# Two-layer state-space and expert block: new chunks, row spreads by DMA, norms with tokens on partitions, new orders

## What was changed

The chunks become 256, 512 and 256 tokens, which gives 48 ticks. B is written to memory once for each chunk and comes back row by row, each row broadcast to 128 partitions by a DMA into one of four slots. Norms are made with tokens on partitions: the centring matmul has the tokens as its stationary side, ScalarE squares with a sum along the row, GpSimd takes the power, the row is scaled by its own factor, and a transpose brings the features back to the partitions. The convolution weights come from a matmul with diagonal matrices; weights arrive in more and smaller transfers. The experts' ranks are laid out so that each partition belongs to one expert, and the gates, written out to 128 columns, are transposed once. The last addition of the recurrence is done by a second matmul. Each engine follows a written list of its own, with PSUM banks named in it (P is TensorE, A ScalarE, V VectorE, G GpSimd, D the DMA queue; c and ys are a tick's spread of C and its sum, sc and da its scan and decay, cen and tr a norm's centring and transpose, h1 and h2 the MLP's hidden layers).

```diff
--- before
+++ after
...
-CHUNKS = [(0, 512), (512, 512)]
...
+CHUNKS = [(0, 256), (256, 512), (768, 256)]
...
-RESTS = [(0, 0, 256), (0, 256, 256), (1, 512, 256), (1, 768, 256)]
-LANES = 2
+REST = 256
+RESTS = [(c, t0 + k) for c, (t0, n) in enumerate(CHUNKS) for k in range(0, n, REST)]
...
-RING = 6
-SPREADS = 3
-PRODS = 2
-B_AHEAD, DBU_AHEAD, DA_AHEAD = 3, 2, 1
...
+PRODS = 3
+SLOTS = 4
...
+ORDERS = {
+    "P": """
+icen.0@5 modp@6 wcf.1@7 wcf.0@6 itr.0@5 dtf.1@7 conv.0.1@5 conv.0.0@6 z.0.0@5 bc.0@6 icen.1@5 mod2@7 c.0
+outf@6 dtf.0@5 itr.1@7 icen.2@6 dt.0.0@5 dt.0.1@7 conv.1.1@6 conv.1.0@7 y0.0 z.1.0@5 z.1.1@6 ys.0 c.1 dt.1.0@5
+ys.1 c.2 dt.1.1@7 bc.1@5 ys.2 c.3 itr.2@7 ys.3 c.4 ys.4 c.5 ys.5 c.6 conv.2.1@5 ys.6 c.7 conv.2.0@7 ys.7 c.8
+z.2.0@6 ys.8 c.9 ys.9 c.10 ys.10 c.11 dt.2.0@5 ys.11 c.12 dt.2.1@6 bc.2@7 ys.12 c.13 ys.13 c.14 ys.14 c.15
+ys.15 y0.1 turn.0@5 cen.0.0@5 c.16 ys.16 tr.0.0@5 c.17 ys.17 c.18 cen.0.1@5 ys.18 c.19 ys.19 c.20 tr.0.1@5
+gate.0.0@5 gate.0.1@6 gate.0.3@7 ys.20 c.21 up.0.3@5 up.0.1@7 up.0.0@6 ys.21 up.0.2@5 gate.0.2@6 c.22 ys.22
+c.23 h1.0.1@5 h1.0.0@6 h1.0.2@7 c.24 ys.23 h1.0.3@5 c.25 ys.24 h2.0.0@5 c.26 h2.0.1@6 ys.25 c.27 ys.26
+h2.0.2@5 c.28 h2.0.3@6 ys.27 c.29 ys.28 down.0@5 c.30 ys.29 c.31 ys.30 cen.0.2@5 ys.31 c.32 turn.1@6 turn.2@7
...
+h1.2.1@6 c.43 ys.42 h2.1.3@5 c.44 ys.43 h2.1.1@7 h2.1.0@6 c.45 ys.44 h2.1.2@5 c.46 ys.45 h1.2.3@3 c.47 ys.46
+down.1@5 ys.47 ao.0@6 cen.1.2@5 turn.3@7 h1.2.0@6 cen.3.0@7 tr.1.2@5 h1.2.2@6 cen.1.3@5 cen.0.4@3 tr.3.0@6
+h2.2.0@7 cen.3.1@6 h2.2.1@5 h2.2.2@7 tr.3.1@5 h2.2.3@6 gate.3.3@5 gate.3.0@7 gate.3.1@6 gate.3.2@3 up.3.0@0
+up.3.2@1 up.3.3@5 up.3.1@3 tr.1.3@6 tr.0.4@1 down.2@7 h1.3.1@5 h1.3.2@6 h1.3.0@7 h1.3.3@5 cen.2.2@6 lg.0@7
+h2.3.2@5 h2.3.1@7 h2.3.3@5 h2.3.0@6 tr.2.2@5 gts.1@7 down.3@6 cen.2.3@5 e1.0.1@7 cen.3.2@6 e1.0.0@3 sw.0@7
+ao.1@0 tr.2.3@5 tr.3.2@6 gts.2@5 cen.3.3@6 cen.1.4@7 cb.0@3 tr.3.3@5 gts.3@5 tr.1.4@6 ao.2@5 e1.1.1@6
...
+""",
...
+"""
+}
...
-                sp.dma_start(x_in[:, 0:n], x[:, 0:n]).then_inc(ld["x0"], 16)
-                sp.dma_start(W1[:], w1s).then_inc(ld["w1"], 16)
-                sp.dma_start(W2[:], w2s).then_inc(ld["w2"], 16)
-                sp.dma_start(wm[:, 2 * P:], wmod[:, 2 * P:]).then_inc(ld["wmod1"], 16)
...
+                sp.dma_start(wnat, w_nat).then_inc(ld["w_nat"], 16)
+                sp.dma_start(wm[:, 0:2 * P], wmod[:, 0:2 * P]).then_inc(ld["wm0"], 16)
+                sp.dma_start(PREP, prep).then_inc(ld["prep"], 16)
+                sp.dma_start(wz[:], w_z).then_inc(ld["w_z"], 16)
+                sp.dma_start(OUTS, outs).then_inc(ld["outs"], 16)
...
+                sp.dma_start(wm[:, 2 * P:], wmod[:, 2 * P:]).then_inc(ld["wm1"], 16)
+                sp.dma_start(W12[:], w12).then_inc(ld["w12"], 16)
+                sp.dma_start(H1[:], wh1).then_inc(ld["h1"], 16)
+                sp.dma_start(H2[:], wh2).then_inc(ld["h2"], 16)
...
+                    if kind == "bout":
+                        c = step[1]
+                        sp.wait_ge(*done("bcf", c))
+                        sp.dma_start(cut(b_rows, c), cut(bcf[0:NS, :], c)).then_inc(b_rows_out[c], 16)
+                    elif kind == "b":
+                        k = step[1]
+                        c, n, t0, T = TICKS[k]
+                        sp.wait_ge(b_rows_out[c], 16)
+                        if k >= SLOTS:
+                            sp.wait_ge(*done("dbu", k - SLOTS))
+                        sp.dma_start(b_sb[:, k % SLOTS, 0:T], b_rows[n:n + 1, t0:t0 + T].to_broadcast([P, T])).then_inc(
+                            b_full[k % SLOTS], 16)
...
-                        if g + B_AHEAD >= 1:
-                            pe.wait_ge(s["b_spread"], g + B_AHEAD)
-                        nc.tensor.matmul(b_all[:, 0:T], sel_bc[:, n, :], bc3[:, t0:t0 + T], start=True,
-                                         stop=True).then_inc(s["b_full"], 1)
...
-                        nc.scalar.activation(b_sb[:, k % SPREADS, 0:T], b_all[:, 0:T], ACT.Copy).then_inc(
-                            s["b_spread"], 1)
...
+                    elif kind == "wcf":
+                        pe.wait_ge(ld["w_nat"], 16)
+                        pe.wait_ge(*done("cdiag", i))
+                        last = nc.tensor.matmul(take(step), wnat[:, i * P:(i + 1) * P],
+                                                cdiag[:, i].rearrange("p k c -> p (k c)"), start=True, stop=True)
...
-                        rows = w1("conv_row").rearrange("p (k c) -> p k c", k=TAPS)[:, :, d * P:(d + 1) * P]
-                        nc.gpsimd.tensor_tensor(w_conv[:, :, d * P:(d + 1) * P], rows, w1("w_in", P, d * P)[:, None, :]
-                                                .to_broadcast([P, TAPS, P]), ALU.mult).then_inc(s["w_conv"], 1)
...
+                        for j in range(NB):
+                            t = t0 + j * P
+                            pairs = {0: [(yg[:, k, t:t + P], woutc[:, k, :]) for k in range(ND)] + [(h_at(t, P), centre)],
+                                     3: [(hc[:, t:t + P], woutc[:, ND, :])]}.get(i, [(xr[:, t:t + P], centre)])
+                            last = several(o[:, j * P:(j + 1) * P], pairs)
+                    elif kind == "tr":
+                        pe.wait_ge(*done("nrm", r, i))
+                        o = take(step)
+                        for j in range(NB):
+                            last = nc.tensor.transpose(o[:, j * P:(j + 1) * P], xn[:, t0 + j * P:t0 + (j + 1) * P], ident)
...
+                    elif kind == "ao":
+                        pe.wait_ge(*done("hm", r))
+                        last = several(take(step)[:, 0:REST], [(w("b_out"), own(b2, r)), (w("b_out"), own(rec, r))])
...
+                        o = take(step)
+                        for k in range(2):
+                            last = several(o[:, k * REST:(k + 1) * REST], [(w("e1", P, (2 * i + k) * P), own(hc, r))])
+                    elif kind == "sw":
+                        pe.wait_ge(*done("wt", r))
+                        o = take(step)
+                        for j in range(NB):
+                            last = nc.tensor.transpose(o[:, j * P:(j + 1) * P],
+                                                       wt[:, t0 // P + j].rearrange("p e i -> p (e i)"), ident)
+                    elif kind == "cb":
+                        for k in range(2):
+                            pe.wait_ge(*done("we", r, k))
+                        last = several(take(step)[:, 0:REST], [(w("e2", P, k * P), own(eg, r)[:, k]) for k in range(NM)])
...
+                def squares(o, place, tile, n):
+                    for j in range(n):
+                        last = nc.scalar.activation(xn[:, (tile + j) * P:(tile + j + 1) * P], o[:, j * P:(j + 1) * P],
+                                                    ACT.Square, bias=v("root_eps"),
+                                                    accum_out=ssq[:, place, tile + j:tile + j + 1])
+                    return last
+
+                def normed(o, place, tile, n):
+                    for j in range(n):
+                        last = nc.scalar.activation(xn[:, (tile + j) * P:(tile + j + 1) * P], o[:, j * P:(j + 1) * P],
+                                                    ACT.Copy, scale=root[:, place, tile + j:tile + j + 1])
+                    return last
...
+                    elif kind == "dbu":
+                        c, n, t0, T = TICKS[k]
+                        pool.wait_ge(*done("du", c))
+                        pool.wait_ge(b_full[k % SLOTS], 16 * (k // SLOTS + 1))
+                        if k >= RING:
+                            pool.wait_ge(*done("prod", k - RING))
+                            if k - RING + NS < NS * NC:
+                                pool.wait_ge(*done("car", k - RING + NS))
+                        last = nc.gpsimd.tensor_tensor(state[:, k % RING, :, 0:T], du[:, :, t0:t0 + T],
+                                                       b_sb[:, k % SLOTS, None, 0:T].to_broadcast([P, ND, T]), ALU.mult)
...
+                def normed(o, place, tiles, n):
+                    return nc.vector.tensor_tensor(
+                        xn[:, tiles.start * P:tiles.stop * P].rearrange("p (j d) -> p j d", d=P),
+                        o[:, 0:n * P].rearrange("p (j d) -> p j d", d=P),
+                        root[:, place, tiles, None].to_broadcast([P, n, P]), ALU.mult)
...
+                        for j in range(tiles.start, tiles.stop):
+                            last = nc.vector.scalar_tensor_tensor(
+                                out=wt[:, j], in0=oh[:, 3, j, :, None].to_broadcast([P, EXPERTS, SHARE]),
+                                scalar=gap[:, j, 1:2], in1=oh[:, 2, j, :, None].to_broadcast([P, EXPERTS, SHARE]),
+                                op0=ALU.mult, op1=ALU.add)
+                    elif kind == "we":
+                        dve.wait_ge(*done("sw", r))
+                        dve.wait_ge(*done("eg", r, i))
```

(264 more changed lines are left out.)

1357 lines of the change are left out of this document (637 added, 720 removed), and 65 rows, old and new, of tables (BEFORE, BEHIND).

## The computation

```python
# layer 0: selective scan, DI = 256 inner channels, 16 states
h = layernorm(x) * (1 + ca) + sa
xs, z = split(h @ W_in.T);  u = silu(causal_conv4(xs) + conv_b)
d_in, B, C = split(u @ W_x.T);  delta = softplus(d_in @ W_dt.T + b_dt)
state[n] = state[n] * exp(delta * A[n]) + delta * u * B[n]     # over tokens, n = 0..15
y = sum_n(state[n] * C[n]) + u * D
x += ga * layernorm((y * silu(z)) @ W_out.T + h, ln_g, ln_b)
h = layernorm(x) * (1 + cb) + sb                               # layer 0: MLP, hidden 512
t = silu(h @ w1) * (h @ w2);  t = gelu(t @ h1);  t = gelu(t @ h2);  x += gb * (t @ w3)
h = layernorm(x) * (1 + ca1) + sa1                             # layer 1: gated recurrence
xp = layernorm(h @ W_in1.T, l_g, l_b);  alpha, beta = sigmoid(xp @ W_gate.T + b)
x += ga1 * (chunked_recurrence(tanh(eig) * alpha, beta * xp) @ W_out1.T)
h = layernorm(x) * (1 + cb1) + sb1                             # layer 1: 8 experts of rank 64, top 2
x += gb1 * 2 * sum_top2(softmax_gate[e] * (gelu(h @ W1[e].T) @ W2[e].T))
```

## Where the time went without the edit

| | |
|---|---|
| median of 3 runs | 312.88 us (312.78, 312.88 and 313.74) |
| profiled execution, from first to last instruction of its slowest core | 311.3 us (8 cores: 308.9 to 311.3) |
| TensorE busy | 258.2 us, 83% |
| VectorE busy | 195.9 us, 63% |
| ScalarE busy | 164.2 us, 53% |
| GpSimd busy | 101.3 us, 33% |
| mean granted TensorE clock, 8 cores | 0.840 to 0.856 |

### One profiled run, no edit

How to read it: one execution, slowest core, us unless ns; L and a number is a source line. 1 busy time by engine, 2 the same in 40 slices (tenths; PEclk the granted TensorE clock), 3 DMA queues, 4 the chain that set the end, 5 groups by cost and what they waited for, 6 DMA issues and landing times.

```text
span 311.3 us, 3643 instructions; the slowest of 8 cores (308.9 to 311.3 us)
## 1 busy us (share of the span) xinstructions
PE 258.2 (83%) x1146; PEld 192.6 (62%) x1146; DVE 195.9 (63%) x347; ACT 164.2 (53%) x299; POOL 101.3 (33%) x85
## 2 busy tenths in 40 slices
PE   2799652988664879868869899999999998877996
PEld 1644422744343546655646788888888887755674
DVE  2110699779899999998998950123310166778464
ACT  1115845488785565745688345357653335625330
POOL 0400084546567576664664100010010034110000
PEclk9999755799955555985899999999999999859569
DMA  7990000000000000000000000000000000000001
GB/s 178 300 359 18 2 0 0 2 0 0 2 0 0 1 0 2 1 1 0 2 0 0 0 2 0 2 0 1 2 1 0 2 0 0 2 0 18 0 17 36
DMA packets 1890, 7.41 MB, mean 24 GB/s; under 512 B 336, under 2 KB 1104, under 8 KB 1744
## 3 DMA queue, kind: packets, MB, share of 16 engines
q1 hardware_dynamic: 1584, 7.01, 7.2%
q10 hardware_dynamic: 288, 0.17, 0.2%
HBM read 6.65 MB, written 0.52 MB: 23 GB/s over the span
## 4 chain that ended last, share of the span: by engine, by line
PE 43%; DVE 16%; issue 4%; ACT 3%; POOL 1%; DVEq 0%; ACTq 0%; POOLq 0%
PE bank L524 9%; PE da L524 7%; DVE state L942 5%; PE c_all L524 5%; DVE prod L952 5%; PE bank L519 4%; PE y L513 3%; PE da L519 3%; PE b_all L524 3%; PE c_all L495 2%; PE b_all L519 1%; PE bank L538 1%; PE c_all L519 1%; POOL state L846 1%; ACT da L689 1%
## 5 line engine op out<-in xcount | busy, mean ns | idle before, releaser
L846 POOL TENSOR_TENSOR state<-du,b_sb 128x1024 f32<-128x1024 f32 x32 | 75.4, 2360 | 72.7 <-ACT b_sb L698 46.5
L689 ACT ACTIVATE da<-delta,neg_a 128x512 f32<-128x512 f32 x64 | 44.0, 690 | 37.4 <-DVE state L942 37.2
L513 PE MATMUL y<-C,prod 128*128 128x128 f32 x256 | 44.7, 333 | 0.0
L513 PEld LDWEIGHTS y<-C,prod 128*128 128x128 f32 x256 | 40.0, 175 | 5.3 <-issue 3.6
L864 POOL TENSOR_TENSOR rstd<-var,minus_half 128x2 f32<-128x2 f32 x20 | 14.7, 739 | 83.4 <-DVE var L1015 83.4
L942 DVE TENSOR_TENSOR_SCAN state<-da,carry,state 128x512 f32<-128x512 f32 x32 | 39.7, 1268 | 0.0
L942 DVE TENSOR_TENSOR_SCAN state<-da,state 128x512 f32<-128x512 f32 x32 | 37.6, 1207 | 3.2 <-ACT da L689 1.7
L952 DVE TENSOR_TENSOR prod<-state,c_all 128x1024 f32<-128x1024 f32 x32 | 38.4, 1199 | 1.5 <-issue 1.3
L495 PE MATMUL c_all<-bc,sel_bc 96*128 96x512 bf16 x32 | 15.5, 483 | 20.5 <-DVE prod L952 20.2
L487 PE MATMUL b_all<-bc,sel_bc 96*128 96x512 bf16 x32 | 16.5, 514 | 9.3 <-ACT b_sb L698 7.6
L495 PEld LDWEIGHTS c_all<-bc,sel_bc 96*128 96x128 bf16 x32 | 3.2, 101 | 32.7 <-issue 32.6
(11 more groups left out here) (261 smaller groups left out, 483.2 us busy)
## 6 DMA issues: line engine op xcount, KB each, us to landing
W<-in_w SPq DMA_DIRECT2D x1, 3524.0 KB, 21.6
W<-in_w SPq DMA_DIRECT2D x1, 768.0 KB, 7.6
W<-in_w SPq DMA_DIRECT2D x1, 736.0 KB, 9.9
h<-in_wmod SPq DMA_DIRECT2D x1, 640.0 KB, 11.4
x_in<-in_x SPq DMA_DIRECT2D x2, 256.0 KB, 8.3
out<-x_in SPq DMA_DIRECT2D x4, 128.0 KB, 1.8
C<-in_consts SPq DMA_DIRECT2D x1, 152.5 KB, 2.7
h<-in_wmod ACTq DMA_DIRECT2D x1, 128.0 KB, 4.7
```

The costliest lines, as they stand in the source:

```text
L513: last = nc.tensor.matmul(y_of(j, d), prod[:, (g - 1) % PRODS, d, j * P:(j + 1) * P], ident, start=False, is_transpose=True, stop=(n == NS ...
L689: nc.scalar.activation(da[d][:, 0:T], delta[:, d, t0:t0 + T], ACT.Exp, scale=neg_a[:, d * NS + n:d * NS + n + 1]).then_inc(s["da"], 1)
L846: nc.gpsimd.tensor_tensor(state[:, k % RING, :, 0:T], du[:, :, t0:t0 + T], b_sb[:, k % SPREADS, None, 0:T].to_broadcast([P, ND, T]), ALU.m ...
```

## A guess before measuring

The prediction took three stages in a row, each with its own limit: the head, scans paced by VectorE, and a tail cleared by TensorE. They summed as 30 + 142 + 85 = 257 us, with a range of 242 to 275.

## Measured

Faster: a run takes 13.7% less time than it did.

The changed kernel takes 269.92 us (median of 5 runs, the fastest 269.71), beside 313.21 us for the kernel before on the same chips: a ratio of 0.8625 with a 95% interval of 0.86 to 0.8649, so 43 us less.

A forecast was written before the change was run, and what follows sets the result against it.

The forecast's parts named there:

- the main step, TensorE's tail work moved into room among the scans: Scans and tail: freed room takes the first two rests' whole MLP and 16 matmuls of the third; 56 matmuls, 21 us.
- the first scan at 30 us, 17 earlier: Head: half-length first chunk, smaller weight transfers and a shorter norm, against B's trip through memory, start the scans at 30 us.
- The scans, forecast 142 us: Scans: 122 us of ticks plus some 20 us of other VectorE work and waits, ending near 172 us instead of 180.
- 3.7 us a full tick and 1.95 us a half one: Scans: VectorE's two scans and a product per tick; 32 half and 16 full ticks give 122 us.
- 20 us on top for its other work and waits: Scans: some 20 us of other VectorE work and waits, added to 122 us of ticks.
- The tail, forecast 85 us: Behind the last scan: the tail falls from 131 to 85 us through moved matmuls, short records gone and interleaved chains.
- 56 matmuls are 21 us: Tail: 56 MLP matmuls moved among the scans are 112 records at 0.19 us each, saving 21 us.
- About 80 short records: Tail: variance and selection matmuls, about 80 short records, and steps of the first rest's attention give 20 us more.
- The 5 us for better interleaved last chains: Tail: orders that interleave the last chains save some 5 us.
- The forecast's way to a slower kernel: Scans: 48 B broadcasts at 5 us pace them, TensorE clocks lower; scans 210 us, kernel 325 us; chance of slower 0.05.

## Afterwards

### Why the prediction came out as it did

The head is the time up to the first scan, the tail what lies behind the last one; a tick is one state's scans, and a rest is the work behind the scans for 256 tokens.

**The main cause** of the 43 us is a tail that is 53 us shorter, and the largest part of it shown by one run is where TensorE's work stands. With only the MLP steps of the second and third rest that stood among the scans (60 matmuls, 23 us of TensorE's work at full clock) moved behind the last tick, the kernel took 295.66 us instead of 269.92, by the ratios to the kernel before 25 us more. The work was the same 206 us; on the slowest core TensorE idled for 15 us more, and its lower clock cost 10 us more. The scans gave back only 4 us, so that work had been running in gaps that cost nearly nothing. The rest of the gain is work that is gone, the head and the clock. Putting the one-column products of the norms and the experts' selections back took 11.5 us (a single run); putting back what the row spreads of B had cost TensorE and ScalarE took 5 us; a head longer by 7.2 us took 7.3 us. Order, norms and spreads put back together took 35 us, 7 less than one by one. The head, which the change had made 10 us shorter in the median of the cores, was not run together with the others; the sum of 35 and 7 to 10 us comes near 43, but it doesn't show that the parts add up. With the three put back TensorE's work and idle time were within 2 us of the kernel before, and what was still missing was the clock: 20 us lost to it instead of 34.

**The total.** The forecast was 257 us with 242 to 275, and 269.92 was measured. Its direction holds, and so does the main step, TensorE's tail work moved into room among the scans. But it was 13 us low: 8 us in the head, 10 in the scans, 2 that lie outside the profiled span (267.9 us), less 7 in the tail, all on the slowest core. That the tail's error ran against the others is luck.

**The head, forecast 30 us, was 38.0 us** on the slowest core (median 35.8). The step "the first scan at 30 us, 17 earlier" had no chain behind it. The saving was 9 us on the slowest core and 10 in the median.

**The scans, forecast 142 us, lasted 152 us** on the slowest core (median 151). This is the step that failed: VectorE was said to pace them at 3.7 us a full tick and 1.95 us a half one, 122 us in all, with 20 us on top for its other work and waits. The 122 us are what its scans and products took (61.3, 20.1 and 40.9 us); its other work took about 6, but it waited some 25 us. Its busy time is little changed (125 us before in the scans' stretch, 128 after), but it is busy 84% of it, where it had been 94%. The first chunk's 16 half ticks took 36 us instead of 31, the 16 full ones 68 instead of 59, the last 16 half ones 49 instead of 31. The largest single wait is 16.4 us of VectorE's product for the spread row of C, which stands in TensorE's in-order queue (us in total, times, longest):

```profile
DVE prod L1030 <- PE bank L544: 16.4, 14, 3.6
```

Why that row comes late isn't settled. With the MLP among the scans taken out they got 4 us shorter, so it can be part of it and not the whole. It is not ScalarE's table loads: there are 33 against 14 before, 27 of them, 34.6 us, during the scans, and a kernel without the switches (so with other values, the functions left out) took 269.04 us with scans of 149 us. The waits form a ring: GpSimd's next input of a scan waits for an old product, the product for TensorE's row, the row for the product before it. Deeper buffers weren't tried.

The Trainium skill, "ScalarE: Activation LUTs", section "What ACT_TABLE_LOAD costs", puts a table load at about 1283 ns, and each switch at twice that with the drain behind it. The trace agrees on the load (1283 ns, 33 times). It shows no drain beside it: one load starts at 102.45 us, 0.02 us behind the end of the activation before it, and the next activation starts at 103.74 us. And with the switches left out the kernel took 0.9 us less in all, so here, off the limiting chain, not even the loads cost more than that.

**The tail, forecast 85 us, was 78 us.** The step "56 matmuls are 21 us" was the right mechanism: 60 matmuls put behind the scans gave 23 us of work and 28 us of tail, since TensorE's clock was also down, at 0.69 for the tail's first 13 us on the slowest core. "About 80 short records" of variance and selection work, with the first rest's steps, were put at 20 us; the norms and selections alone measured 11.5 us, 6 of it in the tail in the median of the cores. In all, TensorE's tail work at full clock fell from 113 to 70 us, close to the 41 us that these two steps add up to. The 5 us for better interleaved last chains didn't show: TensorE's idle time in the tail went from 9 to 8 us. Not forecast was the clock, which had added 9.5 us to the tail before and added nothing after: its last part ran at 0.77 before and at 1.00 after. With order, norms and spreads all put back, the tail is 110 us, still 21 us under before, and the scans 153 us, 21 us over: the chunk sizes and the remaining orders move work from one to the other and were not run apart.

**The forecast's way to a slower kernel**, in which broadcasts of B at 5 us each pace the scans, which then last 210 us, did not happen (48 of them at 5 us would be 240 us, so its 210 doesn't come out of its own terms either). A broadcast of B lands in 3.2 to 3.4 us in the median, with four slots in flight. GpSimd waited for one once on the slowest core, for 2.1 us, and two to four times on the seven others, for 5 to 13 us in all, the longest wait 6.5 us. On the kernel before, B by DMA alone gave about 3.5 us in the median of the four cores of one die, in a run in which two cores of the other die had a lower clock and took 321 us; that decides nothing.

### What to carry to other kernels

When an engine clears a backlog behind a stage that another engine paces, look for what can run inside that stage before making the backlog cheaper: here 60 matmuls, 23 us of work, moved out of the scans' gaps cost 25 us, of which 10 us were the clock that TensorE then lost. Check each stage's forecast with the waits of the pacing engine, since moved work sits in the same in-order queues as the handovers of the stage. A float32 product with a single column is not a small one: 40 of them kept TensorE busy for 10.7 us, 0.27 us each.

### What the runs showed of the hardware

- The clock loss is a term of its own. TensorE's work at full clock was 221 us before and 206 us after, its busy time 258 and 223 us; more than half of the 35 us is the granted clock. In the kernel before it was 0.71 to 0.82 where TensorE was busy 72% to 83% of a stretch, and 1.00 where it was busy throughout. But gaps alone don't tell: the last 28 us of the changed kernel ran at 1.00 with TensorE busy 74% of the time. What made that difference was not found.
- A third clock level showed up beside 1.2 and 2.4 GHz. With B by DMA on the kernel before, cores 2 and 3 worked at 0.81 in the tail and spanned 321 us, cores 0 and 1 of the same die at 1.00 and 307 to 309 us, with TensorE busy 18 of 18 us in all four.

The Trainium skill, "TensorE: Matmul & The Clock Gate", section "Seeing it yourself", tells of a peak-current limit at 13/16 of the clock, 81.2%, that takes a whole die. The trace agrees on the level, 0.81. It differs on the extent: two cores of one die had it and the other two did not.

- A one-column float32 product with a 128x128 weight took 167 to 352 ns a record, two records each, with a weight load of 192 ns (median) beside each. On one core 40 of them were busy for 10.7 us, more than the 40 transposes of 128 columns behind them, 8.6 us.
